# Row-tiled scores for small heads, softmaxes normalized before they are turned, and joined factor ones in a 12-stage decoder kernel

## The chip, the cores and the metric

The kernel runs on all 8 NeuronCores of one Trainium2 chip. Each core takes 4 of the 32 batch items (a "token block" t below is one item: 128 positions by 128 features) and all weights. Nothing is exchanged between cores. The metric is the device time in microseconds of the slowest core, lower is better.

## The reference

Twelve layers run one after another on `x` of 32 x 128 x 128; each is `x = _layernorm(x + layer(x))`. The stages that matter here:

```
# l0x, cross attention over ctx (77 keys), 16 heads of 8, with a mask
scores = jnp.einsum('bhtd,bhsd->bhts', q, k) / np.sqrt(Hd)
attn = jax.nn.softmax(jnp.where(context_mask[:, None, None, :], scores, neg_inf), axis=-1)
out = jnp.einsum('bhts,bhsd->bthd', attn, v).reshape(B, T, D) @ Wp + bp
# l2x, the same with a bias: attn = softmax(q.k + attn_bias); x @ proj_w.T + proj_b
# l1a, windowed self attention, 16 heads of 64; l1x, gated cross attention, 16 heads of 64
weights = jax.nn.softmax(scores, axis=-1); ob = weights @ v
# l3x, two attentions of 8 heads of 16 by factors, then a small MLP, with three layer norms
A = einsum('bhsd,bhse->bhde', softmax(K / SCALE, axis=-1), V)
Bm = einsum('bhsd,bhde->bhse', softmax(Q / SCALE, axis=-1), A)
y = _ln(y + _mhla(y, y, y, ..., masked=True), g1, b1)
y = _ln(y + _mhla(y, mem, mem, ..., masked=False), g2, b2)
y = _ln(y + ffn, g3, b3)
```

The order of the stages is l0a, l0x, l0f, l1a, l1x, l1f, l2a, l2x, l2f, l3a, l3x, l3f.

## The kernel before, in words

Every stage is written as small generator programs, one for each engine and each lane (or each token block). A `yield` ends a step. The table `ORDER` names, for each engine, which program takes its next step; so it fixes the instruction order of each engine by hand, across stages too. Work of two lanes (lane p holds blocks p and p + 2) and of neighbouring stages is interleaved that way. Engines meet only at semaphores (`wait_ge`, `then_inc`). PSUM is 8 banks of 512 fp32 columns, 4 for each lane.

`small_head_attention` (l0x, l2x). A block's keys are spread by GpSimd (line 527): `kspread` holds, for each of the 16 heads, a copy of the 77 keys that is zero outside the 8 rows of that head, so that a matmul over all 128 rows gives one head's scores: 16 x 77 = 1232 columns. They come in three chunks of 6, 6 and 4 heads into banks 1, 2 and 0 (line 597), each followed in l0x by a bf16 matmul with the mask penalties (line 599). VectorE takes the maxima by chunk (line 737; in l2x it adds the bias first, line 732), ScalarE takes 16 exponentials (line 700), TensorE turns them (line 610), ScalarE copies them (line 708), TensorE multiplies by the values in 32-column tiles (line 627). The product with the output weights (line 648) of block t - 2 is issued after the scores of block t.

`wide_head_attention` (l1a, l1x soft; l3a linear). After the exponentials (line 1317) TensorE turns them (line 1183), ScalarE copies them (line 1324), and TensorE multiplies by the values (line 1193). Meanwhile the normalizers go their own way: VectorE sums (line 1420) and inverts, GpSimd spreads them to 64 columns each (line 1100), TensorE turns them (line 1205, 8 transposes a block), ScalarE copies (line 1335), and VectorE multiplies the two (line 1428), which the output matmuls (line 1238) wait for.

`FactorHeads` in `factor_transformer` (l3x). Four blocks run side by side. Queries and keys are separate tiles: VectorE masks, takes maxima, subtracts (lines 2045 to 2056), ScalarE takes exponentials, VectorE sums, inverts and multiplies each (lines 2066 to 2070). After each of the three layers VectorE adds the residual from PSUM (line 2213), and at the end `y + x` (line 2248).

Start. All loads are issued by SyncE (line 2428), in the order ident, x, the three weights of l0a, cols, rows, const, cT, mask, wide, weights of l0x and later ones. `split_rows` cuts the seven bias rows into three bf16 parts on VectorE: first row 0 (lines 2467 to 2477, before any stage), then the other six in one step (`constants`). The bias matmul of l0a (line 2400) waits for row 0.

## Time and profile before

| | before |
|---|---|
| time, median of 3 runs | 504.92 us (491.19 to 521.94) |
| the profiled execution, device time | 488.27 us |
| its span on the slowest core (core 5) | 486.5 us; the others 478.5 to 482.7 |
| busy: TensorE / VectorE / ScalarE / GpSimd | 402.5 / 331.6 / 230.5 / 132.9 us |
| chain that ended last | PE 61%, DVE 18%, ACT 12%, issue 5% |
| mean granted TensorE clock, cores 0 to 7 | 0.889 (core 5) to 0.931 |

Stages end, by the last write to `x` in the timeline of core 5, at about 34 (l0a), 73 (l0x), 106 (l0f), 171 (l1a), 238 (l1x), 261 (l1f), 278 (l2a), 313 (l2x), 360 (l2f), 419 (l3a), 469 (l3x) and 484 us (l3f). No one engine bounds the whole: a change is worth what it takes from the stretch it stands in.

### The profile page before, as it was taken

Reading aid. Unit: us, or ns where it says so; the run is one execution under the profiler, and the core shown is the slowest. Engines: PE = TensorE matmul, PEld = TensorE weight load, DVE = VectorE, ACT = ScalarE, POOL = GpSimd, SP = SyncE. Lnnn points to the kernel's source line nnn. Section 1 sums busy time; section 2 is a strip of 40 time slices with the busy share of each in tenths; the row PEclk is TensorE's granted clock in tenths of the full one; section 3 lists DMA queues with packets and bytes.
Section 4 is the critical chain, followed back from the end, with each engine's and each line's share of the span. In section 5 each row is a group of like instructions: output and inputs, shape, how many; then the busy total and the mean of one; then the engine's idle time right before and its main releaser. Section 6 shows DMA issues by size and latency. Waiting matters only on the chain.

```text
span 486.5 us, 8464 instructions; the slowest of 8 cores (478.5 to 486.5 us)
## 1 busy us (share of the span) xinstructions
PE 402.5 (83%) x2920; PEld 317.6 (65%) x2920; DVE 331.6 (68%) x962; ACT 230.5 (47%) x666; POOL 132.9 (27%) x235
## 2 busy tenths in 40 slices
PE   3469789989999899998477697899999998687645
PEld 2236468867887787876256455689888988565313
DVE  2989847755656645479985668475657466899686
ACT  1328755368758467586232379842212213224232
POOL 4234120120335315434572433200000020112333
PEclk9669955999999999999755989999999999989655
DMA  7704000012000020000150060130021000000000
GB/s 171 255 8 92 1 0 2 1 58 118 2 1 0 2 82 1 1 1 2 40 212 1 0 260 2 44 131 1 0 67 36 1 1 1 1 0 1 1 0 22
DMA packets 10128, 19.75 MB, mean 41 GB/s; under 512 B 2502, under 2 KB 6534, under 8 KB 9574
## 3 DMA queue, kind: packets, MB, share of 16 engines
q1 hardware_dynamic: 10086, 19.22, 12.5%
q8 instruction: 23, 0.38, 0.3%
q14 instruction: 19, 0.16, 0.1%
HBM read 18.95 MB, written 0.26 MB: 40 GB/s over the span
## 4 chain that ended last, share of the span: by engine, by line
PE 61%; DVE 18%; ACT 12%; issue 5%; SPq 1%; DMA 1%; DVEq 1%; POOL 1%; POOLq 0%; ACTq 0%
PE bank L861 5%; PE bank L1136 4%; PE bank L1146 4%; PE bank L1126 4%; PE bank L1238 4%; PE bank L849 4%; PE bank L850 4%; PE bank L1167 3%; PE bank L597 3%; PE bank L1218 3%; PE bank L610 2%; ACT l1a_e L1317 2%; PE bank L1156 2%; ACT l0x_e L700 1%; SPq L2428 1%
## 5 line engine op out<-in xcount | busy, mean ns | idle before, releaser
L943 DVE TENSOR_TENSOR l2f_h<-l2f_sg,bank 128x256 f32<-128x256 f32 x32 | 12.9, 417 | 17.8 <-ACT l2f_sg L894 17.7
L894 ACT ACTIVATE l2f_sg<-bank 128x256 f32<-128x256 f32 x32 | 11.4, 383 | 23.6 <-PE bank L850 23.5
L849 PE MATMUL bank<-l2f_xT,l2f_w_l2f_w 128*128 128x256 f32 x64 | 19.4, 384 | 0.1
L861 PEld LDWEIGHTS bank<-l2f_w_l2f_w,l2f_h 128*128 128x128 f32 x128 | 17.6, 191 | 2.5 <-issue 0.9
L1317 ACT ACTIVATE l1a_e<-bank,l1a_top 128x128 f32<-128x128 f32 x64 | 17.6, 404 | 3.2 <-DVE l1a_top L1412 3.2
L850 PE MATMUL bank<-l2f_xT,l2f_w_l2f_w 128*128 128x256 f32 x64 | 19.0, 379 | 0.0
L861 PE MATMUL bank<-l2f_w_l2f_w,l2f_h 128*128 128x128 f32 x128 | 18.5, 277 | 0.4 <-DVE l2f_h L943 0.4
L1414 DVE TENSOR_TENSOR l3a_w<-bank,w_const 128x512 f32<-128x512 f32 x16 | 10.0, 684 | 11.4 <-PE bank L1167 11.4
L700 ACT ACTIVATE l2x_e<-l2x_e,l2x_top 128x77 f32<-128x77 f32 x64 | 16.9, 355 | 0.9 <-DVE l2x_top L737 0.8
L1317 ACT ACTIVATE l1x_e<-bank,l1x_top 128x77 f32<-128x77 f32 x64 | 14.6, 372 | 5.1 <-DVE l1x_top L1412 5.1
L527 POOL TENSOR_TENSOR l0x_kspread<-l0x_kT,w_const 128x1232 f32<-128x1232 f32 x4 | 9.2, 2297 | 25.4 <-ACT l0x_kT L679 25.4
L1677 POOL TENSOR_SCALAR l3a_n_ve<-l3a_n_mv 128x1 f32<-128x1 f32 x4 | 0.9, 224 | 53.0 <-DVE l3a_n_mv L1660 53.0
L1412 DVE TENSOR_REDUCE l1a_top<-bank 128x4 f32<-128x512 f32 x16 | 10.2, 680 | 7.0 <-PE bank L1172 6.9
L1218 PE MATMUL bank<-l3a_v,l3a_w 128*128 128x65 f32 x128 | 14.9, 275 | 0.1
L1218 PEld LDWEIGHTS bank<-l3a_v,l3a_w 128*128 128x128 f32 x128 | 14.6, 192 | 0.3 <-issue 0.3
L700 ACT ACTIVATE l0x_e<-bank,l0x_top 128x77 f32<-128x77 f32 x64 | 14.3, 355 | 0.8 <-DVE l0x_top L737 0.8
L1309 ACT ACTIVATE l3a_v<-bank 128x512 f32<-128x512 f32 x8 | 4.7, 598 | 20.4 <-PE bank L1146 20.4
L527 POOL TENSOR_TENSOR l2x_kspread<-l2x_kT,w_const 128x1232 f32<-128x1232 f32 x4 | 9.0, 2260 | 15.8 <-ACT l2x_kT L679 15.8
L850 PEld LDWEIGHTS bank<-l2f_xT,l2f_w_l2f_w 128*128 128x128 f32 x64 | 12.2, 190 | 1.6
L1677 POOL TENSOR_SCALAR l2f_res_ve<-l2f_res_mv 128x2 f32<-128x2 f32 x2 | 0.5, 232 | 44.0 <-DVE l2f_res_mv L1660 44.0
L597 PE MATMUL bank<-l0x_kspread,l0x_q 128*128 128x462 f32 (+1 forms) x24 | 11.7, 573 | 0.4 <-DVE l0x_q L755 0.3
L1428 DVE TENSOR_TENSOR l1a_oT<-bank,l1a_oT 128x512 f32<-128x512 f32 x8 | 5.5, 689 | 9.3 <-ACT l1a_oT L1335 8.7
(526 smaller groups left out, 1271.5 us busy)
## 6 DMA issues: line engine op xcount, KB each, us to landing
l2x_fb<-in_fside SPq DMA_DIRECT2D x4, 616.0 KB, 7.4
l2f_w_l2f_w<-in_l2f_w SPq DMA_DIRECT2D x1, 2048.0 KB, 8.5
w_l1a_qkv<-in_l1a_qkv SPq DMA_DIRECT2D x1, 1536.0 KB, 9.7
l1x_w_l1x_wkv<-in_l1x_wkv SPq DMA_DIRECT2D x1, 1024.0 KB, 6.3
l2f_w_l2f_w<-in_l2f_w SPq DMA_DIRECT2D x1, 1024.0 KB, 10.5
l1f_w_l1f_wide<-in_l1f_wide SPq DMA_DIRECT2D x1, 960.0 KB, 4.6
w_l1a_out<-in_l1a_out SPq DMA_DIRECT2D x1, 512.0 KB, 11.1
w_l1f_w<-in_l1f_w SPq DMA_DIRECT2D x2, 256.0 KB, 10.9
```

The source lines that it names most:

```text
L527: pool.tensor_tensor(kspread[:, p], kT[:, p, :].unsqueeze(1).to_broadcast([P, HEADS, S2]), core.mask_h8.unsqueeze(2).to_broadcast([P, HEAD ...
L597: last = pe.matmul(out, q[:, p, :], kspread[:, p, h0:h1, :], start=True, stop=not masked)
L700: last = act.activation(e[:, p, h, :], src, ACT.Exp, bias=top[:, p, h:h + 1])
L849: pe.matmul(pg(c, p)[0:m, :], wg, res.xT[:, p, :], start=True, stop=True)
L850: pe.matmul(pu(c, p)[0:m, :], wu, res.xT[:, p, :], start=True, stop=True).then_inc(hidden_done[p], 1)
L861: last = pe.matmul(ybank(y, p)[:, b * D:(b + 1) * D], h[:, p, c % buffers, b * T:(b + 1) * T], w, start=(k == 0 and b == 0), stop=(k == le ...
L1126: last = pe.matmul(bank[p][Q[half]][:, (c % 4) * T:(c % 4 + 1) * T], wq[:, c * 128:(c + 1) * 128], xT[:, p, :], start=True, stop=True)
L1136: last = pe.matmul(bank[p][KB[half]][:, (c % 4) * K:(c % 4 + 1) * K], wk[:, c * 128:(c + 1) * 128], src, start=True, stop=True)
L1146: pe.matmul(bank[p][V[half]][0:K, :], src, wv[:, half * 512:(half + 1) * 512], start=True, stop=True).then_inc(v_done, 1)
L1218: last = pe.matmul(bank[p][OB[c]][:, (h - h0) * (HD + 1):(h - h0 + 1) * (HD + 1)], w[:, p, place[h], :], v[:, p, h, :], start=True, stop=True)
L1238: last = pe.matmul(bank[p][Y][:, 0:D], (oT[:, p] if soft else oT)[:, c, :], wo[:, c, :], start=(c == 0), stop=(c == 7 and not bias_row))
L1317: last = act.activation(e[:, p, h, :], scores_in(p, c)[:, h - h0, :], ACT.Exp, bias=top[:, p, h:h + 1])
```

## The change

It does five things, and the table `ORDER` is written anew for all engines.

1. Small heads: the keys are spread over 4 heads' width only (308 columns; head h in rows 8h to 8h+7, column group h mod 4). Four matmuls with 32 rows each, one per 32-row tile of the array, write chunk c into bank c. All four banks must be free for it: the wait for the copy of the output (`y_ready`) is added, `output(t - 2)` is issued ahead of `scores(t)`, and `keys(t + 2)` waits for the exponentials of block t, since bank 3 now holds scores. There are four chunks in place of three.
2. Soft wide heads: VectorE sums, inverts and multiplies the exponentials chunk by chunk, before they are turned. GpSimd's spreading, the transposes of the normalizers and VectorE's multiply of the output are gone; ScalarE copies the output in place of the normalizers.
3. l3x: queries and keys lie side by side and go through maxima, subtraction, exponential and normalization as 128 x 256; the causal mask is added by a bf16 matmul; residuals are added on TensorE by an identity matmul into the same bank; `x + b3` is made by GpSimd ahead of time and takes the place of the last bias and of `y + x`.
4. Loads: ScalarE issues cols, row 0, cT, const, the other rows, mask and wide before its program; SyncE issues x and the weights.
5. `split_rows` yields between its steps, so the six other rows are cut in pieces among the work of l0a.

The diff, cut to its core (the new `ORDER`, and the counts that follow from four chunks, are left out):

```diff
 
-CHUNKS = [(0, 6), (6, 12), (12, 16)]
...
-    kT, kspread = st.sb("kT", [P, LANES, S2]), st.sb("kspread", [P, LANES, HEADS, S2])
+    kT, kspread = st.sb("kT", [P, LANES, S2]), st.sb("kspread", [P, LANES, 4, S2])
...
+                pool.wait_ge(scores_done, count(t - LANES, 4, 3))
+            pool.tensor_tensor(kspread[:, p], kT[:, p, :].unsqueeze(1).to_broadcast([P, 4, S2]),
+                               core.mask_h4.unsqueeze(2).to_broadcast([P, 4, S2]), ALU.mult).then_inc(spread, 1)
...
+                pe.wait_ge(exped, count(u - LANES, 4, 3))
             pe.matmul(bank[p][KB][:, 0:S2], wk[:, :], core.cT[:, u, 0:S2], start=True, stop=True).then_inc(k_done, 1)
...
                 pe.wait_ge(pen_ready, 1)
+            pe.wait_ge(v_raw_ready, count(u))
+            if u >= LANES:
+                pe.wait_ge(rT_ready, count(u - LANES))
+                pe.wait_ge(oT_ready, count(u - LANES))
+
...
+
             for c, (h0, h1) in enumerate(CHUNKS):
-                out = bank[p][SCORE_BANK[c]][:, 0:(h1 - h0) * S2]
-                if c == 0 and u >= LANES:
-                    pe.wait_ge(rT_ready, count(u - 2))
-                if c == 2 and u >= LANES:
-                    pe.wait_ge(oT_ready, count(u - 2))
-                last = pe.matmul(out, q[:, p, :], kspread[:, p, h0:h1, :], start=True, stop=not masked)
-                if masked:
-                    last = pe.matmul(out, ones3[:, :], pen[:, u, :].unsqueeze(1).to_broadcast([KP, h1 - h0, S2]),
-                                     start=False, stop=True)
-                last.then_inc(scores_done, 1)
-                yield
+                rows = slice(TILE * c, TILE * (c + 1))
+                if c == Y and u >= LANES:
+                    pe.wait_ge(y_ready, count(u - LANES))
+                last = pe.matmul(bank[p][c][:, 0:4 * S2], q[rows, p, :], kspread[rows, p, :, :], start=True, stop=not masked)
+                if not masked:
+                    last.then_inc(scores_done, 1)
+            if masked:
+                for c in range(4):
+                    pe.matmul(bank[p][c][:, 0:4 * S2], ones3[:, :], pen[:, u, :].unsqueeze(1).to_broadcast([KP, 4, S2]),
+                              start=False, stop=True).then_inc(scores_done, 1)
+            yield
 
         def weigh(u):
-            pe.wait_ge(exped, count(u, 3, 2))
...
+            if t >= LANES:
+                output(t - LANES)
+                yield
             yield from scores(t)
-            if t >= LANES:
-                yield
-                output(t - LANES)
...
-            if soft:
-                yield
-
-                pool.wait_ge(inverted, count(t))
-                for k in range(2):
-                    pairs, of = whole[:, p, 4 * k:4 * k + 4, :], rinv[:, p, 8 * k:8 * k + 8]
-                    last = pool.tensor_copy(pairs.rearrange("p f (a d) -> p (f a) d" if cross else "p f (a d) -> p a f d", a=2),
-                                            of.unsqueeze(2).to_broadcast([P, 8, HD]) if cross else
-                                            of.rearrange("p (a f) -> p a f", a=2).unsqueeze(3).to_broadcast([P, 2, 4, HD]))
-                last.then_inc(spread, 1)
             yield
             n2.pool_rstd(pool, p, count(t))
...
-                pe.wait_ge(exped, count(t, NC, max(chunk_of(4 * c + 3), EB[c])))
+                pe.wait_ge(e_ready, count(t, NC, chunk_of(4 * c + 3)))
...
-                if half == 0:
-                    yield
-                    pe.wait_ge(spread, count(t))
-                    for k in range(2):
...
-                        for at in range(4):
-                            last = pe.transpose(bank[p][RT[k]][:, at * T:(at + 1) * T], whole[:, p, 4 * k + at, :], core.ident)
-                        last.then_inc(r_turned, 1)
...
-                act.wait_ge(r_turned, count(t, 2, half))
-                act.activation(oT[:, p, 4 * half:4 * half + 4, :].rearrange("p c t -> p (c t)"), bank[p][RT[half]][:, :],
-                               ACT.Copy).then_inc(rT_ready, 1)
+                act.wait_ge(o_done, count(t, 2, half))
+                act.activation(oT[:, p, 4 * half:4 * half + 4, :].rearrange("p c t -> p (c t)"), bank[p][PV[half]][:, :],
+                               ACT.Copy).then_inc(oT_ready, 1)
 
...
-            dve.tensor_reduce(sums[:, p, :], e[:, p], AX.X, ALU.add).then_inc(summed, 1)
-            dve.wait_ge(summed, count(t))
-            dve.reciprocal(rinv[:, p, :], sums[:, p, :]).then_inc(inverted, 1)
-            for half in range(2):
-                yield
-                dve.wait_ge(rT_ready, count(t, 2, half))
-                dve.wait_ge(o_done, count(t, 2, half))
...
-                dve.tensor_tensor(heads, bank[p][PV[half]][:, :], heads, ALU.mult).then_inc(oT_ready, 1)
+        def normalize_weights(t):
...
+            for c, (h0, h1) in enumerate(CHUNKS):
+                if c:
+                    yield
+                dve.wait_ge(exped, count(t, NC, c))
+                dve.tensor_reduce(sums[:, p, h0:h1], e[:, p, h0:h1, :], AX.X, ALU.add).then_inc(summed, 1)
+                dve.wait_ge(summed, count(t, NC, c))
+                dve.reciprocal(rinv[:, p, h0:h1], sums[:, p, h0:h1]).then_inc(inverted, 1)
+                yield
+                dve.wait_ge(inverted, count(t, NC, c))
+                dve.tensor_tensor(e[:, p, h0:h1, :], e[:, p, h0:h1, :],
+                                  rinv[:, p, h0:h1].unsqueeze(2).to_broadcast([P, h1 - h0, K]), ALU.mult).then_inc(e_ready, 1)
...
+            last = pe.matmul(self.area(t, k)[0:rows, :], rhs, w[:, :], start=True, stop=not add_mask)
+            if add_mask:
+                pe.matmul(self.by_head(self.area(t, k)), self.core.identb[:, :],
+                          self.core.diagb[:, :].unsqueeze(1).to_broadcast([P, self.H, self.E]), start=False, stop=True)
...
-            last = pe.matmul(self.area(t, 0), self.rows[:, t, u, 0, :], self.wo[:, u, :],
-                             start=(u == 0), stop=(u == 1))
+            last = pe.matmul(self.area(t, 0), self.rows[:, t, u, 0, :], self.wo[:, u, :], start=False, stop=(u == 1))
         last.then_inc(self.y_done, 1)
...
+        act.wait_ge(self.low, n)
+        act.activation(self.qk[:, t].rearrange("p k d -> p (k d)"), self.qk[:, t].rearrange("p k d -> p (k d)"), ACT.Exp,
+                       scale=0.5).then_inc(self.exped, 1)
...
+        top, src = self.top[:, t, :], self.by_head(self.pair(t))
+        dve.tensor_reduce(top, src, AX.X, ALU.max).then_inc(self.top_ready, 1)
+        dve.wait_ge(self.top_ready, n)
+        dve.tensor_tensor(self.both(t), src, top.unsqueeze(2).to_broadcast([P, 2 * self.H, self.E]), ALU.subtract).then_inc(self.low, 1)
...
+    def dve_normalize(self, dve, t):
+        n, tot = t + 1, self.tot[:, t, :]
+        dve.wait_ge(self.exped, n)
+        dve.tensor_reduce(tot, self.both(t), AX.X, ALU.add).then_inc(self.summed, 1)
+        dve.wait_ge(self.summed, n)
+        dve.reciprocal(tot, tot).then_inc(self.inverted, 1)
+        dve.wait_ge(self.inverted, n)
+        dve.tensor_tensor(self.both(t), self.both(t), tot.unsqueeze(2).to_broadcast([P, 2 * self.H, self.E]), ALU.mult).then_inc(self.ready, 1)
...
+        pool.tensor_tensor(xb[:, t], core.x[:, t:t + 1, :], w["b3x"].unsqueeze(1), ALU.add).then_inc(xb_ready, 1)
...
+        pe.matmul(area(t, 0), core.ident, y[:, t, 0, :], start=True, stop=False)
+        pe.matmul(area(t, 0), zT[:, t, :], w["l3x_d2"][:, :], start=False, stop=True).then_inc(f_done, 1)
...
 
-        def add(k, before, ready):
+        def moments(k, ready):
             dve.wait_ge(ready, n)
-            dve.tensor_tensor(s[:, t], area(t, 0).unsqueeze(1), before, ALU.add).then_inc(y_summed[k], 1)
-            dve.wait_ge(y_summed[k], n)
...
+            norms[k].dve_moments(dve, t, n, area(t, 0).unsqueeze(1))
 
         def scale(k):
-            norms[k].dve_centre(dve, t, n, s[:, t], s[:, t], w[f"g{k + 1}"]).then_inc(y_centred[k], 1)
+            norms[k].dve_centre(dve, t, n, s[:, t], area(t, 0).unsqueeze(1), w[f"g{k + 1}"]).then_inc(y_centred[k], 1)
             dve.wait_ge(y_centred[k], n)
+            if k == 2:
+                dve.wait_ge(xb_ready, n)
...
+    x, beside, late = core.first_loads[:2], core.first_loads[2:4], []
+    core.load(core.cT[:, :, 0:S2], core.dram["cT"], "ctx", beside)
+    beside += core.first_loads[4:]
+    core.load(core.rows[:, 1:, :], core.dram["rows"][:, 1:, :], "const", beside)
...
-    return early + core.stages[1].loads + late
+    return x + core.stages[0].loads + core.stages[1].loads + late, beside
...
         last.then_inc(cast, 1)
+        yield
         dve.wait_ge(cast, n + 2)
...
+            for tile, dram, group in beside:
+                act.dma_start(tile, dram).then_inc(core.loaded[group][0], 16)
             core.run("scalar", act)
 
```

Three places of the order. First VectorE at the start of the program, before the change (the rows after the small first split, where six bias rows are cut and then l0a's q, k, v are clipped):

```order
L2487 CAST identb<-w_ident 128x128
L2488 CAST bandb<-w_const 128x128
L2467 CAST bias_parts<-w_rows 96x768
L2472 TENSOR_TENSOR w_rows<-w_rows,bias_parts 32x768 x2
L2477 CAST bias_parts<-w_rows 32x768 x2
L2472 TENSOR_TENSOR w_rows<-w_rows,bias_parts 32x768
L2477 CAST bias_parts<-w_rows 32x768
L433 TENSOR_SCALAR l0a_q_60<-l0a_q_58 128x256
L435 TENSOR_SCALAR l0a_k_61<-l0a_k_59 128x256
```

and after it:

```order
L2477 CAST identb<-w_ident 128x128
L2478 CAST bandb<-w_const 128x128
L2479 CAST diagb<-w_const 128x16
L2453 CAST bias_parts<-w_rows 96x768
L2459 TENSOR_TENSOR w_rows<-w_rows,bias_parts 32x768 x2
L436 TENSOR_SCALAR l0a_q_60<-l0a_q_58 128x256
L438 TENSOR_SCALAR l0a_k_61<-l0a_k_59 128x256
L440 TENSOR_SCALAR l0a_v_62<-bank 128x256
L436 TENSOR_SCALAR l0a_q_60<-l0a_q_58 128x256
L438 TENSOR_SCALAR l0a_k_61<-l0a_k_59 128x256
L440 TENSOR_SCALAR l0a_v_62<-bank 128x256
L443 TENSOR_SCALAR l0a_s_64<-l0a_s_63 128x256
```

The clips of l0a's q, k and v now stand after the first three pieces of the split; the other three pieces come later.

Second, TensorE in l0x, around the scores of block 2, before:

```order
L627 MATMUL bank<-l0x_eT,l0x_v 32x128 x4
L597 MATMUL bank<-l0x_kspread,l0x_q 128x462
L599 MATMUL bank<-l0x_pen,l0x_ones_95 128x462
L597 MATMUL bank<-l0x_kspread,l0x_q 128x462
L599 MATMUL bank<-l0x_pen,l0x_ones_95 128x462
L597 MATMUL bank<-l0x_kspread,l0x_q 128x308
L599 MATMUL bank<-l0x_pen,l0x_ones_95 128x308
L610 MATMUL bank<-w_ident,l0x_e 77x128 x16
L627 MATMUL bank<-l0x_eT,l0x_v 32x128 x8
L648 MATMUL bank<-l0x_w_l0x_wp,l0x_oT 128x128
```

and after:

```order
L619 MATMUL bank<-w_ident,l0x_e 77x128 x8
L657 MATMUL bank<-l0x_w_l0x_wp,l0x_oT 128x128
L636 MATMUL bank<-l0x_eT,l0x_v 32x128 x4
L604 MATMUL bank<-l0x_kspread,l0x_q 128x308 x4
L609 MATMUL bank<-l0x_pen,l0x_ones_95 128x308 x4
L636 MATMUL bank<-l0x_eT,l0x_v 32x128 x4
L644 MATMUL bank<-w_ident,w_x 128x128
L645 MATMUL bank<-l0x_w_l0x_wv,w_cT 77x128
```

The three full-height score matmuls with their penalties became one group of four tiles and one group of four penalties, and the output matmul with the weights `wp` moved from behind them to ahead of them.

Third, VectorE in l1a, from the sums of block 0 on, before:

```order
L1660 BN_AGGR l1a_n_mv<-l1a_n_bn 128x2
L1412 TENSOR_REDUCE l1a_top<-bank 128x4 x2
L1420 TENSOR_REDUCE l1a_sums<-l1a_e 128x16
L1422 RECIPROCAL l1a_rinv<-l1a_sums 128x16
L1412 TENSOR_REDUCE l1a_top<-bank 128x4 x2
L1428 TENSOR_TENSOR l1a_oT<-bank,l1a_oT 128x512 x2
L1685 TENSOR_SCALAR l1a_xn<-w_x,l1a_n_mv,l1a_n_rstd 128x128
L1656 BN_STATS l1a_n_bn<-w_x 128x6
```

and after:

```order
L1643 BN_AGGR l1a_n_mv<-l1a_n_bn 128x2
L1405 TENSOR_REDUCE l1a_sums<-l1a_e 128x4
L1407 RECIPROCAL l1a_rinv<-l1a_sums 128x4
L1410 TENSOR_TENSOR l1a_e<-l1a_e,l1a_rinv 128x512
L1405 TENSOR_REDUCE l1a_sums<-l1a_e 128x4
L1407 RECIPROCAL l1a_rinv<-l1a_sums 128x4
L1410 TENSOR_TENSOR l1a_e<-l1a_e,l1a_rinv 128x512
L1405 TENSOR_REDUCE l1a_sums<-l1a_e 128x4
L1407 RECIPROCAL l1a_rinv<-l1a_sums 128x4
```

One sum, one reciprocal and two multiplies of the output became, per block, four times a sum, a reciprocal and a multiply of 128 x 512 exponentials.

## Rows read from the trace of the kernel before

**Rows 1.** Busy time by engine in six stretches, one for each stage or group touched.
```profile
core 5: us, PE busy (x) PEld busy (x) DVE busy (x) ACT busy (x) POOL busy (x), PEclk, DMA share, GB/s
12.00:34.00 22.00, 11.28 (x41) 6.91 (x41) 19.70 (x48) 5.79 (x18) 6.98 (x7) 0.61 0.45 143
34.00:73.00 39.00, 33.82 (x263) 22.55 (x261) 29.33 (x85) 28.11 (x98) 10.63 (x17) 0.84 0.15 31
106.00:171.00 65.00, 62.13 (x574) 50.33 (x573) 37.06 (x69) 44.74 (x134) 20.62 (x31) 1.00 0.09 34
171.00:238.00 67.00, 60.16 (x511) 50.00 (x509) 44.10 (x104) 43.61 (x127) 26.64 (x46) 1.00 0.05 16
278.00:313.00 35.00, 29.39 (x252) 19.77 (x253) 25.04 (x61) 28.74 (x94) 10.65 (x17) 0.95 0.23 91
419.00:469.00 50.00, 33.03 (x157) 22.99 (x158) 42.32 (x170) 13.82 (x50) 13.66 (x34) 0.81 0.00 1
```

**Rows 2.** Timeline of the start: start us, us, engine, line, operation, [idle before].
```profile
5.04 0.69 PE L311 MATMUL bank<-w_ident,w_x 128*128 128x128 f32 x2 [5.04 <-DMA w_x<-in_x]
...
9.60 0.23 DVE L2460 CAST ident<-w_ident 128x128 f16<-128x128 f32 x1 [7.70 <-DMA w_rows<-in_rows]
...
11.65 0.23 DVE L2487 CAST identb<-w_ident 128x128 bf16<-128x128 f32 x1
...
11.68 0.28 PE L2400 MATMUL bank<-bias_parts,pick 96*128 96x256 bf16 x1 [2.48 <-DVE bias_parts L2477]
...
12.51 1.91 DVE L2472 TENSOR_TENSOR w_rows<-w_rows,bias_parts 32x768 f32<-32x768 f32 x2
...
17.17 0.29 DVE L433 TENSOR_SCALAR l0a_q<-l0a_q 128x256 f16<-128x256 f32 x1
```

**Rows 3.** DMA issues: name, queue, count, KB each, median us from issue to landing.
```profile
w_const<-in_const SPq DMA_DIRECT2D x1, 279.0 KB, 6.2
```

**Rows 4.** Timeline of TensorE in stage l2x: the matmuls of one block each.
```profile
279.17 4.03 PE L597 MATMUL bank<-l2x_kspread,l2x_q 128*128 128x462 f32 x6 [0.48 <-DVE l2x_q L755]
...
288.53 2.28 PE L597 MATMUL bank<-l2x_kspread,l2x_q 128*128 128x462 f32 x6
...
292.49 0.65 PE L627 MATMUL bank<-l2x_eT,l2x_v 96*32 96x128 f32 x16
```

**Rows 5.** Chain that ended last, by line, over 278 to 313 us (l2x).
```profile
by line: PE bank L597 17.5%; DVE l2x_sums L742 11.6%; ACT l2x_e L700 11.5%; DVE l2x_e L732 10.5%; DVE l2x_top L737 8.8%; ACT l2x_eT L708 5.5%; issue 3.9%; PE bank L627 3.8%; ACT L894 3.7%; ACT L897 3.7%; DVE l2x_rinv L746 3.5%; PE bank L642
```

**Rows 6.** Chain pieces in stage l1a, in order of time: start us, us, what.
```profile
112.58 1.09 PE bank L1167 x16
113.68 0.54 PE bank L1172 x2
```

**Rows 7.** Chain piece in stage l0x: one penalty matmul of 462 columns.
```profile
36.33 0.21 PE bank L599
```

**Rows 8.** Groups by line and form, 106 to 171 us: xcount | busy us, mean ns.
```profile
L1205 PE MATMUL bank<-w_ident,l1a_qT 128*128 128x128 f32 x32 | 4.4, 279 | 0.7 <-POOL l1a_qT L1100 0.6
...
L1420 DVE TENSOR_REDUCE l1a_sums<-l1a_e 128x16 f32<-128x2048 f32 x4 | 9.1, 2271 | 0.0
...
L1428 DVE TENSOR_TENSOR l1a_oT<-bank,l1a_oT 128x512 f32<-128x512 f32 x8 | 5.5, 689 | 9.3 <-ACT l1a_oT L1335 8.7 <-PE bank L1193 0.4 <-issue 0.2
...
L1100 POOL COPY l1a_qT<-l1a_rinv 128x512 f32<-128x512 f32 x8 | 4.7, 612 | 10.4 <-DVE l1a_rinv L1422 10.4
```

**Rows 9.** Groups of VectorE by line and form, 419 to 469 us (l3x).
```profile
L2080 DVE STREAM_TRANSPOSE l3x_rows<-bank 128x256 f32<-128x256 f32 x14 | 5.4, 424 | 0.7 <-PE bank L2011 0.6
...
L2213 DVE TENSOR_TENSOR l3x_s<-bank,l3x_y 128x128 f32<-128x128 f32 x8 | 2.3, 287 | 2.8 <-PE bank L2176 2.5 <-PE bank L2018 0.2
...
L2070 DVE TENSOR_TENSOR l3x_q<-l3x_q,l3x_tot 128x128 f32<-128x128 f32 x6 | 1.8, 292 | 0.2
...
L2068 DVE RECIPROCAL l3x_tot<-l3x_tot 128x8 f32<-128x8 f32 x8 | 1.6, 203 | 0.3
...
L2066 DVE TENSOR_REDUCE l3x_tot<-l3x_q 128x8 f32<-128x128 f32 x6 | 1.6, 269 | 0.0
```

281 lines of the change are left out of this document (124 added, 157 removed).

## The prediction

> **What bounds the kernel now.** First the page's share of the chain that ended last: TensorE 61%, VectorE 18%, ScalarE 12%. That mean hides unlike stages, so the second view is busy time by stretch [rows 1]. Read from it, for each stretch, how near each engine comes to its length. In l1a TensorE is busy 62.1 of 65 us and in l1x 60.2 of 67, at a granted clock of 1.00: these two are TensorE's. In l3x VectorE is busy 42.3 of 50 us and TensorE 33.0: that one is VectorE's. From 12 to 34 us (rest of l0a) VectorE is busy 19.7 of 22 us, TensorE 11.3 at a granted clock of 0.61. l0x and l2x lie between: TensorE 33.8 of 39 and 29.4 of 35, ScalarE 28.1 and 28.7. The third view is the timeline of the start [rows 2]; the fourth the chain of l2x, where the score matmuls of line 597 are the largest piece, 17.5% of 35 us, 6.1 us [rows 5].
>
> **Start.** VectorE first gets data at 9.60, after 7.7 us idle for the bias rows, while `x` was there for TensorE at 5.04; the bias matmul then runs at 11.68 after 2.48 us idle; and VectorE works on the split of the other rows from 11.65 until l0a's q is clipped at 17.17, 5.5 us [rows 2]. After the change the small loads have ScalarE's queue and leave at once, so I let row 0 land with `x`, at about 5.1. The small split took 9.60 to 11.65, 2.05 us, and ends at 7.2. `const` took 6.2 us to land [rows 3]; fourth on its queue, issued near 2.3, it lands near 8.5. Then come two casts, the first cast of the rows and the 1.91 us of line 2472, 12.51 + 1.91 - 11.65 = 2.8 us of work, and a small cast of 0.2: q is clipped near 11.5, 5.6 us sooner. TensorE does not hold it: it reached the bias at 11.68 - 2.48 = 9.2. What is put off (the rest of 5.5 us, about 2.6) must still be done before 73 us on a VectorE that is 90% busy until 34. Bounds: 2 us, if the put-off pieces and slower landings (the DMA queues were 0.45 busy even in 12 to 34 us) eat the rest [rows 1], and 5.6. VectorE's own earlier beginning, 9.6 - 5.1 = 4.5, is the value I take: **-4.5**. ScalarE's seven issues are hidden: it is idle until `x` has landed and been turned.
>
> **Small heads, l0x and l2x.** A block's six score instructions take 2.28 us at the full clock level (2.4 GHz) and 4.03 at the lower one (1.2) [rows 4]. The trace has no 32-row tile. Bounds from the nearest rows: no overlap, 4 x 308 columns are the same 1232, 2.28 us; full overlap, a quarter, 0.57. Other tiles show how near it comes: four 32-column tiles do 16 instructions of 128 columns in 0.65 us [rows 4]; 64-row pairs do 16 in 1.09 [rows 6], while the scores cost 2.28 / 2464 = 0.93 ns for a column of an instruction. 2048 columns would be 1.9 us: so 1.7 times faster for two tiles, 2.9 for four. 2.28 / 2.9 = 0.79; saved 1.5 a block, two thirds. On the chain that is 0.66 x 6.1 = 4.0 us in l2x, and as much in l0x, with the same four blocks and a busier TensorE. What is added: a fourth chunk costs VectorE one more fixed part. From 128 columns at 292 ns and 256 at 424 [rows 9] the fixed part is about 160 ns, 0.65 us for four blocks in l0x, and twice that in l2x, where the bias is added by chunk too, at 25.0 of 35 us mostly beside ScalarE. The wait for `y_ready` puts one output matmul and its copy ahead of block t's scores; queued behind it on TensorE is the other lane, which goes on being fed by its own exponentials. Of these and of the switches below I let 0.5 reach the chain: **-3.5 in each stage**, bounds 0 and 6. GpSimd's spreading falls to a quarter and is worth nothing more: the keys are made a block ahead.
>
> The pieces show what changing the tiling costs: two 512-column bf16 matmuls after a group of 64-row tiles take 0.54 us [rows 6], one of 462 columns 0.21 [rows 7], so 0.46 for two and 0.08 for the switch; eight switches are 0.6 us of TensorE in each stage. The Trainium skill (TensorEngine Tiling (Array Packing), Key Properties) says that a change of tiling mode drains TensorE; by that rule without a price each block would pay twice, and the trace agrees only so far as 0.08 us each.
>
> **Wide heads, l1a and l1x.** Gone are 32 transposes of line 1205 a stage, 4.4 us of a TensorE that is busy 96% and 90%, and eight GpSimd copies of 0.61 us [rows 8]. ScalarE keeps two copies of a block. VectorE before: 2.27 us of sums and two multiplies of 0.69, 3.65 a block. After: four sums of 2.27 / 4 = 0.57, four reciprocals of 0.20 [rows 9], four multiplies of 128 x 512 at 0.69, 5.8 a block. That is 8.7 us more in l1a, 37.1 to 46 of 65: hidden behind TensorE. l1x has 77 keys to 128, about 60% of that. The new wait is TensorE's for `e_ready`: the first chunk of a block is late by 0.57 + 0.20 + 0.69 = 1.5 us, in which the other lane's projections run; what is queued behind is ScalarE's copy of the weights. At the far end the output no longer waits for sums, GpSimd, transposes, copy and multiply. I take four fifths of 4.4: **-3.5 in each stage**, bounds 0 (the wait eats it) and 6 (the tail's 1.4 us of multiplies too).
>
> **l3x.** Of VectorE per block, before: first attention five instructions before the exponentials, second four, two normalizations of six, and 3 + 1 additions: 25 of about 0.27 (reductions 269, multiplies 292, reciprocals 203, adds 287 ns [rows 9]), 21 x 0.283 + 4 x 0.203 = 6.75 us. After: eight of 256 columns at 0.42 (the 256-column transposes cost 424) and two reciprocals of 0.2: 3.8. Saved 2.95, in four blocks 11.8 of 42.3 us. Added: three identity matmuls a block and one bf16 mask on a TensorE with 17 us to spare, and one GpSimd addition made before it is wanted. What is late next is the blocks' own chain through TensorE, ScalarE and GpSimd. Bounds: half, 5.9, if that chain bounds the second half of the stage, and 11.8. Between, nearer to VectorE's share 42.3 / 50 in the stage but not all: **-8.5**.
>
> **Sum.** 4.5 + 3.5 + 3.5 + 3.5 + 3.5 + 8.5 = 27 us off the profiled execution's 488.3 (span 486.5 and 1.8 around it): **461 us**. The median of the three runs shown, 504.9, stands 3.4% above that execution and their spread is 31 us; my number is for an execution like the profiled one.
>
> **Rivals.** *The small heads give nothing*: TensorE is quicker, but ScalarE (28.7 of 35 us) and VectorE bound l0x and l2x, or the tiles run one after another: 461 + 7 = 468. For it: ScalarE's share; against it: 6.1 us of line 597 on the chain. The Trainium skill (TensorEngine Tiling (Array Packing), PSUM Bottleneck) warns of just that, that after a fourfold TensorE speedup the emptying of PSUM may bound. *The wide stages give nothing*: TensorE waits for VectorE at each block, 468, and if none of the 1.5 us is covered in eight blocks, 12 more, 480. Against: VectorE at 70% there. *Little comes of it*: start 2, l3x 5.9, all else 0: 480. *Slower*: in l1a and l1x the new waits break up TensorE's work so that the granted clock falls to the lower level, as in the thinner stretch 12 to 34 us (0.61) [rows 1]. Each us of TensorE's work there costs one more; from 468 it takes 30 us, a quarter of the 122 us busy in the two stages, to pass 498, and a third gives 508. Against: the other lane fills the waits.
>
> **Chances.** Forecast: 0.62, own range 447 (all high ends: 5.6 + 12 + 12 + 11.8 = 41.4) to 473 (12 us worse: start and l3x at their low ends, 5.1, and half of the small and wide heads' 14). Small heads nothing 0.10; wide stages nothing 0.08; little 0.12; slower 0.08. Faster by over 2% (below 478.5; 2% is about what can be told from no change) is the first three: 0.80; within 2% 0.12; slower 0.08. To leave out no more than 2 in 10 the range goes from 446 to 486, which takes in the second, third and fourth case, with some 6 us above the last for what a single execution may differ.
>
> **What would show it.** l0a's q clip near 11.5 us and l0x done 4 us sooner plus its own gain. The four score tiles of a block within 0.8 us, not 2.3. l1a near 61 us with VectorE at 46 busy, and few waits of TensorE for line 1410's multiply. l3x near 41 us with VectorE near 31 busy. The prediction is wrong if TensorE waits long for `e_ready`, if its granted clock falls below 1.00 in l1a or l1x, or if l0x and l2x keep their length with a faster score group.

## The result and the profile after

The changed kernel takes 469.9 us (median of 4 runs, 468.2 to 472.7), the kernel before 498.1 in the same comparison (4 runs, 488.2 to 521.9). The ratio is 0.960, with a 95% interval of 0.950 to 0.971: faster. A second comparison of the same two gave 0.974 (0.966 to 0.982), which alone would leave open whether it is 2%. Executions of one kernel fall into a faster and a slower state; the ratios are of the faster ones alone, and so are all profiles shown. The profiled execution took 468.2 us, where the prediction made its sum against the 488.3 us of before: 20.1 us less in place of 27. Part of the 20.1 is chance: in the profiled execution of before, core 5 took 486.5 us and the other seven 478.5 to 482.7. By the median of the cores, in the table below, the kernel is 17.2 us shorter.

The page of the kernel after, its totals, then its chain that ended last:

```profile
PE 385.4 (83%) x2904; PEld 307.6 (66%) x2904; DVE 332.3 (71%) x967; ACT 230.7 (49%) x658; POOL 114.3 (25%) x223
...
PE 66%; DVE 18%; ACT 7%; issue 5%; DMA 1%; POOL 1%; DVEq 0%; SPq 0%; POOLq 0%; ACTq 0%
```

Busy time by stretch, for the stretches of [rows 1] (now earlier and of other lengths):

```profile
core 7: us, PE busy (x) PEld busy (x) DVE busy (x) ACT busy (x) POOL busy (x), PEclk, DMA share, GB/s
...
12.00:32.00 20.00, 10.48 (x49) 6.59 (x48) 15.95 (x44) 5.90 (x20) 3.66 (x7) 0.67 0.40 136
32.00:72.00 40.00, 33.15 (x278) 23.25 (x279) 35.01 (x98) 29.05 (x97) 7.61 (x17) 0.80 0.12 31
102.00:166.00 64.00, 61.24 (x564) 49.73 (x564) 47.76 (x106) 44.94 (x135) 18.11 (x27) 1.00 0.12 34
166.00:223.00 57.00, 49.59 (x433) 41.80 (x433) 43.12 (x116) 40.45 (x119) 21.71 (x36) 1.00 0.06 18
262.00:299.00 37.00, 29.31 (x254) 20.79 (x255) 24.02 (x64) 27.27 (x89) 7.59 (x17) 0.82 0.27 87
407.00:451.00 44.00, 34.85 (x192) 24.74 (x192) 36.11 (x126) 14.75 (x46) 14.43 (x36) 0.90 0.00 1
```

Against [rows 1] three things are to be seen. l1x is 57 us where it was 67, with 10.6 us less TensorE work in it. l3x has 6.2 us less of VectorE. And l0x and l2x, where the score matmuls were made quicker, did not get shorter: in l2x TensorE is as busy as before (29.3 us), and its granted clock stands at 0.82, not 0.95.

How long a stage is was read as the time from the last write to `x` of the stage before to its own last write. Single executions differ by some us, and so do the cores of one execution, so the table has the median of the eight cores of the profiled execution (the start of the last row of VectorE's timeline that writes `x` counts as the end of a stage):

| stretch | before | after | change | predicted |
|---|---|---|---|---|
| start to the end of l0a | 33.7 | 31.2 | -2.5 | -4.5 |
| l0x | 37.0 | 39.4 | +2.4 | -3.5 |
| l0f | 29.8 | 31.3 | +1.5 | 0 |
| l1a | 65.7 | 63.7 | -2.0 | -3.5 |
| l1x | 66.4 | 57.0 | -9.4 | -3.5 |
| l1f | 22.7 | 23.6 | +0.9 | 0 |
| l2a | 16.9 | 14.7 | -2.2 | 0 |
| l2x | 35.0 | 37.0 | +2.0 | -3.5 |
| l2f and l3a | 106.0 | 106.3 | +0.3 | 0 |
| l3x | 49.3 | 42.7 | -6.6 | -8.5 |
| l3f | 14.8 | 13.4 | -1.4 | 0 |
| last write | 477.4 | 460.2 | -17.2 | -27 |

So most of the gain is l1x's and l3x's, and the small heads of l0x and l2x, for which 7 us were forecast, cost 4.4 (2.2 with what l2a gained). The tiles of a first block are what was predicted. The timeline of TensorE after has its four tiles (two instructions each) at the full clock level in 0.80 us, where 0.79 was worked out, and those of the second block at the lower level in 1.41. But the third and fourth blocks of l2x take 1.38 to 1.40 us though the clock is at its full level:

```profile
256.46 0.80 PE L604 MATMUL bank<-l2x_kspread,l2x_q 32*128 32x308 f32 x8
...
262.59 0.79 PE L651 MATMUL bank<-l2x_xT,l2x_w_l2x_wq 128*128 128x128 f32 x2 [3.19 <-DVE w_x L337]
263.86 1.41 PE L604 MATMUL bank<-l2x_kspread,l2x_q 32*128 32x308 f32 x8 [0.48 <-DVE l2x_q L764]
...
272.94 0.46 PE L657 MATMUL bank<-l2x_w_l2x_wp,l2x_oT 128*128 128x128 f32 x2 [0.57 <-DVE l2x_oT L760]
273.32 1.39 PE L604 MATMUL bank<-l2x_kspread,l2x_q 32*128 32x308 f32 x8
...
282.68 1.38 PE L604 MATMUL bank<-l2x_kspread,l2x_q 32*128 32x308 f32 x8
```

In these two the fourth tile waits for `y_ready`: the output matmul of line 657 has written into its bank, ScalarE copies that out (line 729, 273.60 to 273.88), and the fourth tile starts at 273.93, 0.6 us behind the first. All eight cores show it. In l0x the third block takes 0.86 and the fourth 1.32 to 1.34.

### The profile page after: what moved, and what is told of

Same layout as the page of the kernel before. It is cut to its first block, busy times and chain, and to the rows that moved or that the text cites. A ratio compares the mean times of both kernels' runs of the same rounds, so it can differ in the third digit from the quotient of the medians.

```text
span 466.3 us, 8429 instructions; the slowest of 8 cores (462.3 to 466.3 us)
## 1 busy us (share of the span) xinstructions
PE 385.4 (83%) x2904; PEld 307.6 (66%) x2904; DVE 332.3 (71%) x967; ACT 230.7 (49%) x658; POOL 114.3 (25%) x223
## 4 chain that ended last, share of the span: by engine, by line
PE 66%; DVE 18%; ACT 7%; issue 5%; DMA 1%; POOL 1%; DVEq 0%; SPq 0%; POOLq 0%; ACTq 0%
PE bank L870 5%; PE bank L1123 5%; PE bank L1133 5%; PE bank L1143 5%; PE bank L858 4%; PE bank L859 4%; PE bank L1220 4%; PE bank L1164 4%; PE bank L1203 3%; PE bank L619 2%; PE bank L1181 2%; PE bank L1191 2%; PE bank L604 2%; PE bank L636 2%; DMA l0a_w_l_wv<-in_l_wv 1%
## 5 line engine op out<-in xcount | busy, mean ns | idle before, releaser
L952 DVE TENSOR_TENSOR l2f_h<-l2f_sg,bank 128x256 f32<-128x256 f32 x32 | 12.9, 418 | 15.1 <-ACT l2f_sg L903 15.0
L859 PE MATMUL bank<-l2f_xT,l2f_w_l2f_w 128*128 128x256 f32 x64 | 19.8, 393 | 0.0
L858 PE MATMUL bank<-l2f_xT,l2f_w_l2f_w 128*128 128x256 f32 x64 | 19.7, 391 | 0.0
L709 ACT ACTIVATE l2x_e<-l2x_e,l2x_top 128x77 f32<-128x77 f32 x64 | 16.9, 352 | 1.5 <-DVE l2x_top L746 1.4
L1299 ACT ACTIVATE l1x_e<-bank,l1x_top 128x77 f32<-128x77 f32 x64 | 14.7, 351 | 4.3 <-DVE l1x_top L1394 4.3
L709 ACT ACTIVATE l0x_e<-bank,l0x_top 128x77 f32<-128x77 f32 x64 | 14.7, 355 | 2.7 <-DVE l0x_top L746 2.7
L1203 PE MATMUL bank<-l3a_v,l3a_w 128*128 128x65 f32 x128 | 14.9, 275 | 0.1
L619 PE MATMUL bank<-w_ident,l2x_e 128*77 128x128 f32 x64 | 12.1, 355 | 2.4 <-ACT l2x_e L709 2.3
L1376 DVE COPY l1x_v<-bank 77x512 f32<-77x512 f32 x8 | 5.5, 688 | 11.6 <-PE bank L1143 11.6
L619 PEld LDWEIGHTS bank<-w_ident,l2x_e 128*77 128x77 f32 x64 | 10.7, 208 | 3.7 <-ACT l2x_e L709 3.1
L1410 DVE TENSOR_TENSOR l1a_e<-l1a_e,l1a_rinv 128x512 f32<-128x512 f32 x16 | 11.1, 695 | 0.6
L870 PE MATMUL bank<-l0f_w_l0f_wd,l0f_h 128*128 128x128 f32 x64 | 10.0, 303 | 1.3 <-DVE l0f_h L952 1.0
L1405 DVE TENSOR_REDUCE l1a_sums<-l1a_e 128x4 f32<-128x512 f32 x16 | 10.8, 674 | 0.4 <-ACT l1a_e L1299 0.3
```

Source lines behind the costliest of these rows:

```text
L619: last = pe.transpose(bank[p][c][0:S2, j * T:(j + 1) * T], e[:, p, 4 * j + c, :], core.ident)
L709: last = act.activation(e[:, p, h, :], src, ACT.Exp, bias=top[:, p, h:h + 1])
L858: pe.matmul(pg(c, p)[0:m, :], wg, res.xT[:, p, :], start=True, stop=True)
L859: pe.matmul(pu(c, p)[0:m, :], wu, res.xT[:, p, :], start=True, stop=True).then_inc(hidden_done[p], 1)
L870: last = pe.matmul(ybank(y, p)[:, b * D:(b + 1) * D], h[:, p, c % buffers, b * T:(b + 1) * T], w, start=(k == 0 and b == 0), stop=(k == le ...
L1203: last = pe.matmul(bank[p][OB[c]][:, (h - h0) * (HD + 1):(h - h0 + 1) * (HD + 1)], w[:, p, place[h], :], v[:, p, h, :], start=True, stop=True)
```

## The experiments

The time of a whole run is given first, then the stages (medians of eight cores, as in the table). All were set beside the kernel before on their own chip.

**The changed kernel again**, for the spread of all that follows.

> The changed kernel again, to have its stage lengths on the chip of the next three. Both theories: 468 to 472 us, 0.95 to 0.97 of the kernel before; l2x (last write of l2a to last write of l2x) near 37 us with a granted TensorE clock of 0.82 to 0.84 in it, l0x near 40 us.

Measured: 473.4 us (465.9 in the profiled execution), ratio 0.974 (0.966 to 0.982), both a little above what was expected. No stage is off by more than 0.5 us from the table (l0x 39.9, l2x 36.9, last write 460.0). Lengths of stages repeat far better than total times, and verdicts below go by them.

**Tiles undone alone.** Full-height matmuls over keys that are spread over all 16 heads, with the new banks, waits and order:

```diff
-kspread = st.sb("kspread", [P, LANES, 4, S2])
+kspread = st.sb("kspread", [P, LANES, HEADS, S2])
-last = pe.matmul(bank[p][c][:, 0:4 * S2], q[rows, p, :], kspread[rows, p, :, :], ...)
+last = pe.matmul(bank[p][c][:, 0:4 * S2], q[:, p, :], kspread[:, p, h0:h1, :], ...)
```

> The changed kernel with its scores made full height again (128 rows, keys spread over all 16 heads' width), in the same banks, with the same waits and the same order. Only the tiling is undone. Theory A (a lighter TensorE is granted the lower clock level more of the time in l2x, which gives the gain of the tiles back): the granted clock in l2x rises from 0.83 towards 1.00, l2x stays within 1 us of 37 although TensorE has 1.5 us more a block at full clock, and the whole is within 2 us of the changed kernel. Theory B (the tiles gain what was predicted, 1.5 us a block on the chain, and the new waits for whole banks eat it): undoing the tiles costs 4 us in l2x and 4 in l0x, whole 476 to 480.

Measured: 492.2 us. l0x 45.8 (+6.4), l2a 20.2 (+5.5), l2x 41.9 (+4.9), start 34.5 (+3.3), last write 482.5: 22.3 us later. Without its tiles the new kernel's last write comes 5.1 us later than that of the one before (477.4). The undoing also makes GpSimd's product four times as wide again, which an experiment below takes apart. Tiles and product together are worth more than the 7 us forecast; something else in the new small heads takes it all back.

**Work for TensorE in l2x**: six identity matmuls a block once the bias has been added.

```diff
+            pe.wait_ge(bias_added, count(u, 4, 3))
+            for _ in range(6):
+                pe.matmul(bank[p][2][:, 384:512], core.ident, core.x[:, u, :], start=True, stop=True)
```

> The changed kernel with six matmuls of the identity (128 x 128 fp32, 1.3 us at the full level) put in for each block of l2x while TensorE waits for the exponentials, into columns that nothing reads. Theory A: the granted clock in l2x rises (0.9 or more), the transposes behind become shorter, and l2x gets 1 to 3 us shorter though work was added. Theory B: the clock does not matter; l2x stays or gets up to 3 us longer.

Measured: 474.2 us, ratio 0.976 (0.967 to 0.985). l2x 41.7, 4.7 us longer; its clock did not rise on most cores (0.79 to 0.83 on seven). Neither theory had that: no rise of the clock, and a stage that is longer by more than 3 us. Put there, the fill (10 us of TensorE) seems to delay what is wanted; it says nothing for or against the clock yet.

**Only GpSimd's product at full width**, the tiles kept:

```diff
-kT[:, p, :].unsqueeze(1).to_broadcast([P, 4, S2]), core.mask_h4...
+kT[:, p, :].unsqueeze(1).to_broadcast([P, HEADS, S2]), core.mask_h8...
-last = pe.matmul(..., q[rows, p, :], kspread[rows, p, :, :], ...)
+last = pe.matmul(..., q[rows, p, :], kspread[rows, p, h0:h1, :], ...)
```

> The changed kernel with four 32-row tiles on TensorE as they are, and only GpSimd's product back to its full width of 16 heads (1232 columns, 2.3 us in place of 0.70; each tile reads the 308 columns of its own heads). With full-height matmuls as well (run before this one) l0x was 6.0 us and l2x 4.7 us longer. Theory A, that loss was TensorE's (24 matmuls of 308 columns, some 0.25 us each, 5.9 us a stage): here l0x and l2x grow by under 1.5 us each. Rival B, it was GpSimd's, since the keys of block t + 2 now wait for the exponentials of block t and the product for them: l0x and l2x grow by 3 to 6 us each.

Measured: 478.8 us, ratio 0.988 (0.974 to 1.002). l0x +1.5, l2x +1.2 and l2a +4.9 (19.6 us); last write 9.4 us later. So of the 22.3 us above 9.4 come with GpSimd's product and 12.9 with TensorE's matmuls (l0x 4.9, l2x 3.7, the rest mostly at the start and in l2f). For l0x and l2x that is theory A; l2a neither theory named. In it the product is made for l2x's first blocks, between l2a's own work (timelines of this run, then of the changed kernel):

```profile
254.44 2.27 POOL L529 TENSOR_TENSOR l2x_kspread<-l2x_kT,w_const 128x1232 f32<-128x1232 f32 x1
254.73 2.31 DVE L337 TENSOR_SCALAR w_x<-l2a_r,l2a_res_mv,l2a_res_rstd 128x128 f32<-128x128 f32 x2
256.93 0.45 PE L644 MATMUL bank<-w_ident,w_x 128*128 128x128 f32 x1 [2.68 <-DVE w_x L337]
...
261.12 2.25 POOL L529 TENSOR_TENSOR l2x_kspread<-l2x_kT,w_const 128x1232 f32<-128x1232 f32 x1 [2.31 <-ACT l2x_kT L688]
```

```profile
252.47 0.70 POOL L529 TENSOR_TENSOR l2x_kspread<-l2x_kT,w_const 128x308 f32<-128x308 f32 x1
252.74 0.78 DVE L337 TENSOR_SCALAR w_x<-l2a_r,l2a_res_mv,l2a_res_rstd 128x128 f32<-128x128 f32 x2
253.41 0.31 PE L644 MATMUL bank<-w_ident,w_x 128*128 128x128 f32 x1 [1.15 <-DVE w_x L337]
...
255.92 0.70 POOL L529 TENSOR_TENSOR l2x_kspread<-l2x_kT,w_const 128x308 f32<-128x308 f32 x1 [0.98 <-ACT l2x_kT L688]
```

The two products are 3.1 us longer than in the changed kernel, but what reaches the end goes by VectorE. Its write of `x` (line 337) takes 0.34 us by itself; the first one, running beside the wide product, takes 1.5 to 2.2 us on the eight cores and ends with the product, though it reads nothing of it. Most other instructions of VectorE beside such a product keep their length; a copy (line 755, 0.25 us) is stretched like the write. TensorE waits for that write (2.68 us idle), and behind the gap the granted clock falls: over l2a it is 0.50 to 0.65 on seven cores, with 18.6 to 19.9 us, and 0.81 on core 7, with 16.1 us; in the changed kernel it is 0.80 to 0.85, with a median of 14.7. So about 1.4 of the 4.9 is there without the fall of the clock, and the rest goes with it; the two were not tried apart. In the kernel before, the same write stood beside the same wide product and took 2.3 to 2.4 us on all eight cores. That is the size of the 2.2 us that l2a gained; that it is the cause was not tried alone.

**Keys of l2x earlier**: they wait for the bias additions only.

```diff
-                pe.wait_ge(exped, count(u - LANES, 4, 3))
+                pe.wait_ge(bias_added if biased else exped, count(u - LANES, 4, 3))
```

> The changed kernel, where in l2x alone TensorE's keys of block t + 2 wait only until the bias has been added to the scores of block t (then bank 3 is free), and no longer for its exponentials. In the changed kernel the keys' matmul runs at 265.64 and 274.97 us, just behind waits for exponentials, and TensorE, GpSimd and the next scores follow it. Theory A, this wait is a good part of what took the tiles' gain back in l2x (37.0 us as the median of the cores, 35.0 before the change): l2x 1 to 2.5 us shorter, near 465 us in all. Rival B, the keys are early enough and the clock or ScalarE's exponentials bound l2x: no stage moves by more than 0.5 us.

Measured: 472.8 us, ratio 0.967 (0.958 to 0.977). l2x 37.9 as the median, 0.9 longer and not shorter, 35.5 to 41.0 on single cores. So theory A falls: the wait of the keys is not what holds l2x. But the cores of this one execution differ more than the kernels do, and with them their granted clock. Two of its cores over their l2x:

```profile
259.90:295.40 35.50, 28.55 (x254) 19.97 (x255) 24.10 (x64) 27.36 (x90) 7.62 (x17) 0.86 0.24 90
```

```profile
263.30:302.00 38.70, 31.74 (x253) 22.43 (x254) 24.12 (x65) 27.23 (x90) 7.59 (x17) 0.73 0.23 83
```

VectorE, ScalarE and GpSimd did the same to 0.13 us; at 0.86 the stage took 35.5, at 0.73 38.7. The mean clock is not the whole of it, as the longest l2x, 41.0 us on core 5, had 0.75.

**The gap filled**: eight identity matmuls where TensorE idled 3.19 us ahead of line 651.

```diff
         def project(u):
+            if biased and u == 1:
+                pe.wait_ge(bias_added, count(0, 4, 3))
+                for _ in range(8):
+                    pe.matmul(bank[0][2][:, 384:512], core.ident, wq[:, :], start=True, stop=True)
```

> The changed kernel with eight identity matmuls of 128 columns (0.28 us each at the full clock level) on TensorE in the gap of 3.2 us ahead of the queries of l2x's second block (259.4 to 262.6 us), where it waits for l2a's last write; their result is not used. After that gap the granted clock is 0.50 until 267 us, and the four score tiles take 1.41 us, not 0.80. Theory A, the clock that falls behind such gaps is what takes part of the gain back: the clock stays at 1.00 behind the filled gap and l2x gets 1 to 3 us shorter. Rival B, the clock falls all the same or later, or the time is set by VectorE's writes and ScalarE's exponentials: l2x the same within 0.5 us, or longer by what the fill delays (up to 1).

Measured: 474.1 us, ratio 0.963 (0.948 to 0.978). l2x as the median 37.8, but 34.5 on two cores (at 0.95 and 0.89), 40.8 on two others (at 0.77, where three cores took 37.7 to 37.8 at 0.76 to 0.77). Busy time in stretches of 5 us, of the changed kernel's core 7:

```profile
262.00:267.00 5.00, 3.56 (x17) 2.40 (x18) 2.46 (x8) 2.45 (x10) 0.33 (x1) 0.50 0.00 0
...
282.00:287.00 5.00, 3.49 (x18) 2.62 (x19) 4.25 (x14) 4.61 (x20) 1.64 (x4) 0.81 1.03 302
```

and of this kernel's core 2, then core 0, in the same stretches:

```profile
262.00:267.00 5.00, 3.61 (x36) 2.73 (x36) 3.38 (x10) 3.55 (x14) 0.70 (x1) 1.00 0.00 0
...
282.00:287.00 5.00, 3.94 (x24) 3.21 (x24) 4.86 (x14) 4.60 (x19) 1.80 (x6) 0.66 0.89 364
287.00:292.00 5.00, 4.12 (x59) 3.07 (x59) 3.13 (x7) 4.51 (x12) 0.30 (x1) 1.00 0.01 5
```

```profile
262.00:267.00 5.00, 2.82 (x20) 1.98 (x20) 3.24 (x10) 3.52 (x15) 1.03 (x3) 0.90 0.02 3
...
282.00:287.00 5.00, 3.78 (x19) 3.25 (x17) 4.60 (x13) 4.61 (x18) 1.75 (x5) 0.61 1.01 290
287.00:292.00 5.00, 4.31 (x33) 2.63 (x35) 3.67 (x7) 3.89 (x12) 1.74 (x4) 0.50 0.63 257
```

Behind the filled gap the clock is higher on both, 1.00 and 0.90 in place of 0.50, and on all eight cores the second block's tiles take 0.80 us, not 1.41. In the changed kernel l2x begins on every core with a stretch at the lower level; here three cores have none there, and on five it is half as long and comes later. So theory A's first half holds in the main. Core 2 then keeps its clock but for one dip, 0.95 over its l2x and 34.5 us; on core 0 it falls at 283 and stays down until 297, and its l2x takes 37.7 us. Nothing is gained on the whole, as the clock falls later on most cores; that this is by the later gaps was not tried.

**The split of the six bias rows in one piece again.**

```diff
-        yield from split_rows(core, dve, slice(1, len(ROWS)), 5, core.filled)
+        for _ in split_rows(core, dve, slice(1, len(ROWS)), 5, core.filled):
+            pass
+        for _ in range(4):
+            yield
```

> The changed kernel with the split of the six other bias rows in one piece again, ahead of l0a's clips on VectorE. The changed kernel's l0a ends at 31.2 us as the median of the cores, before the change 33.7, and with the loads all on SyncE 29.5. Theory A, the start's gain comes from the pieces: l0a ends 2.5 to 3 us later, near 34, of which l0x gives back under 1. Rival B, what VectorE puts off is missing later, so that the pieces are worth nothing in the end: l0a later by 2.5 us, but l0x shorter by as much, its end within 0.7 us of the changed kernel's 70.6 (median of the cores).

Measured: 472.8 us, ratio 0.966 (0.956 to 0.977). l0a ends at 31.7, 0.5 us later, not 2.5. l0a's q is clipped at 16.16 and 16.91; in the changed kernel at 13.44 and 16.56. Both theories fall: the second clip, behind which the rest of l0a follows, hardly moves. It waits for ScalarE and TensorE (2.21 us idle ahead of it in the changed kernel), whose work comes late here, as the next experiment shows.

**The early loads issued by SyncE**, behind l0a's weights:

```diff
-    x, beside, late = core.first_loads[:2], core.first_loads[2:4], []
+    x, late = core.first_loads[:2], []
+    beside = list(core.first_loads[2:])
...
-    return x + core.stages[0].loads + core.stages[1].loads + late, beside
+    return x + core.stages[0].loads + beside + core.stages[1].loads + late, []
```

> The changed kernel with cols, row 0, const, cT, the other rows, mask and wide issued by SyncE behind l0a's weights and ahead of l0x's, as before; the order and the split in pieces stay. If the second queue brought the start's gain, l0a ends 2 us later than 31.5 and the whole is 2 us longer (470 to 472); if the split in pieces brought it, l0a ends within 0.5 us of 31.5 and the whole stays.

Measured: 469.2 us, ratio 0.966 (0.958 to 0.975). l0a ends at 29.5, 1.7 us sooner than with ScalarE's queue. TensorE's timeline at the start of the changed kernel:

```profile
6.00 1.12 PE L314 MATMUL bank<-w_ident,w_x 128*128 128x128 f32 x4 [6.00 <-DMA w_x<-in_x]
9.60 1.22 PE L378 MATMUL bank<-l0a_xT,l0a_w_l_wq 128*128 128x256 f32 x2 [2.49 <-DMA l0a_w_l_wv<-in_l_wv]
...
12.32 0.42 PE L2383 MATMUL bank<-bias_parts,pick 96*128 96x256 bf16 x1
```

and with the loads on SyncE:

```profile
4.88 1.11 PE L314 MATMUL bank<-w_ident,w_x 128*128 128x128 f32 x4 [4.88 <-DMA w_x<-in_x]
6.14 1.19 PE L378 MATMUL bank<-l0a_xT,l0a_w_l_wq 128*128 128x256 f32 x2
```

With the second queue `x` comes 1.1 us and the first projection 3.5 us later; that the small loads took the DMA engines from `x` and l0a's weights is the likely reading. Medians of the eight cores, from the kernel before to the changed one to this one: the second clip of q at 17.9, 16.2 and 14.7 us, and the rest of l0a behind it 16.0, 14.9 and 14.8. So the changed kernel without its second queue has a start that is 4.2 us shorter than before. Of the 1.7 us that this is ahead of the changed kernel nothing arrives: l0x takes 0.7 back, and the last write is at 461.3, 1.1 later than there.

**Weights of l1a not rounded**, VectorE's 24 instructions left out that run in l0x:

```diff
         for j, w in enumerate(rows):
-            dve.tensor_scalar(w, w, row_inv[:, j:j + 1], ROUND, ALU.mult, ALU.add)
+            if j == len(rows) - 1:
+                dve.tensor_scalar(w, w, row_inv[:, j:j + 1], ROUND, ALU.mult, ALU.add)
```

> The changed kernel without the 24 VectorE instructions that multiply and round l1a's query, key and value weights (0.21 us each, 5.0 us); they are left out, so l1a's numbers are other ones, and no instruction of l0x itself is touched. In the changed kernel they run in l0x, with two more sums of those weights that before ran in l0a, and VectorE is busy 35 of 39.4 us there (31 of 37.0 before). At the same granted clock (0.96) l0x is 38.2 us, and 36.3 before the change. Theory A, VectorE has become what bounds l0x, and what the start saved is paid there: l0x 2 to 5 us shorter (35 to 37.5 as the median of the cores). Rival B, the weights' work lies in VectorE's idle time, and l0x waits in its own chain (all four banks free, then scores, maxima, exponentials, transposes): shorter by under 1 us.

Measured: 472.1 us, ratio 0.967 (0.953 to 0.981). l0x 40.1. Two cores at one clock, over their l0x, this kernel's and the changed one's:

```profile
31.40:70.30 38.90, 29.84 (x278) 20.52 (x278) 30.18 (x72) 29.85 (x101) 7.61 (x17) 0.91 0.12 31
```

```profile
30.90:69.80 38.90, 29.87 (x278) 20.53 (x278) 34.88 (x96) 29.91 (x101) 7.61 (x17) 0.91 0.13 32
```

VectorE has 4.7 us less to do and the stage is as long, 38.9 us: the rounding lies in VectorE's idle time, as theory B has it. That l0x waits in its own chain is what is left of that theory, and is not shown by this.

**Transposes given back to l1a and l1x** (8 of 16 a block done twice):

```diff
+                    if j < 2:
+                        pe.transpose(bank[p][EB[c]][0:K, j * T:(j + 1) * T], e[:, p, 4 * c + j, :], core.ident)
                     last = pe.transpose(bank[p][EB[c]][0:K, j * T:(j + 1) * T], e[:, p, 4 * c + j, :], core.ident)
```

> The changed kernel with 8 of the 16 transposes of exponentials of each block in l1a and l1x done twice: 32 more transposes of 128 columns in a stage, the TensorE work (4.4 us a stage) that the change took out, and nothing for VectorE, ScalarE or GpSimd. The changed kernel's l1a is 63.7 us and its l1x 57.0. Theory A, TensorE bounds both stages (busy 61.1 of 63.8 and 49.7 of 57.0): l1a near 68 and l1x near 61, some 476 us in all. Rival B, in l1x the chain through VectorE and ScalarE bounds, and what l1x gained came from the shorter chain of the normalizers: l1a near 68, but l1x below 59.

Measured: 475.3 us, ratio 0.981 (0.970 to 0.993). l1a 65.8 (+2.1), l1x 59.3 (+2.3). The transposes cost less than I set, TensorE being busy 64.0 and 52.1 us over the two stages where it was 61.1 and 49.7; of what they cost, 2.9 and 2.4, nearly all shows in both stages. TensorE bounds both: theory A, with a smaller size. By that size the 64 transposes that the change took out are worth 4.4 us of the time of the two stages, not 8.8.

**Sums of exponentials twice** on VectorE in l1a and l1x:

```diff
+                dve.tensor_reduce(spare[:, p, h0:h1], e[:, p, h0:h1, :], AX.X, ALU.add)
                 dve.tensor_reduce(sums[:, p, h0:h1], e[:, p, h0:h1, :], AX.X, ALU.add).then_inc(summed, 1)
```

> The changed kernel with each chunk's sum of exponentials in l1a and l1x taken twice on VectorE (the first into a spare tile): 16 more of 0.67 us in l1a, 10.8 us, and 12 of 0.57 us in l1x, 6.8 us. Theory A, VectorE lies beside TensorE: it would be busy 58 of 64 us in l1a and 50 of 57 in l1x, and the stages grow by under 2 us each, the others not at all. Rival B, the chunk's way from exponentials over VectorE to the transposes is on the path: some 4 us or more in one of the stages, 475 us or more in all.

Measured: 482.0 us, ratio 0.993 (0.987 to 0.999). l1a 70.0 (+6.3), l1x 59.4 (+2.4): rival B. Waits of TensorE in l1a, in this kernel and in the changed one (us in total, times, longest):

```profile
PE bank L1182 <- DVE l1a_e L1412: 4.8, 5, 1.5
```

```profile
PE bank L1181 <- DVE l1a_e L1410: 0.2, 1, 0.2
```

In the changed kernel TensorE hardly waits for the product, but the cover is used up: of 10.8 us that VectorE gets on top in l1a 6.3 go to the end, though it is busy 56 of 71 us only.

**l3x undone alone**, in the new order; of the class `FactorHeads` and its block the lines of before stand again, as:

```diff
-        dve.tensor_reduce(tot, self.both(t), AX.X, ALU.add).then_inc(self.summed, 1)
+            m.dve_normalize(dve, t, 1)
+            m.dve_normalize(dve, t, 0)
```

> The changed kernel with the before's form of l3x (queries and keys apart in maxima, subtraction, exponential and normalization, sums of the residuals on VectorE), in the changed order. The changed kernel's l3x is 43.3 us, the before's 50.6. Theory A, VectorE's work is what bounds l3x: its 42 us in place of 31 to 36 come back onto the end, l3x 49 to 52 us, the other stages as they are, and about 475 to 478 us in all where the changed kernel's fast runs are 466 to 468. Rival B, the gain of 7.3 us came from the new order and the VectorE work saved is hidden: l3x below 46 us, under 470 in all.

Measured: 474.0 us, ratio 0.980 (0.967 to 0.994). l3x 48.9 (+6.2), the stages ahead of it the same to 0.5 us: theory A, at its low end. That part of the change, with TensorE's and GpSimd's share in it, is worth 6.2 us. The new order alone is not what shortened l3x.

## Why the prediction was right or wrong

The forecast was 461 us for an execution like the profiled one, and it came to 468.2, inside its range and faster as said. The sum was too large by 7 us against the two profiled executions, and by 10 against the medians of the table (-17.2 in place of -27); core 5 of before, slower than the others, makes the difference, and that is luck. It is luck too that the total is not further off: l0x and l2x together missed by 11.4 us, which l1x's gain and two stages that the sum left at nothing (l2a, l3f) partly made up. Three steps were wrong and not only mis-sized.

**Start: the failed step is "TensorE does not hold it: it reached the bias at 9.2".** With the second queue it reached it at 12.32. The first clip of q came at 13.44, not 11.5; the other rows' split waited for its load until 10.56, not 8.5; and the second clip came at 16.56, where before it was 17.92. Of the -4.5, -2.5 came. The step took TensorE's time from the old queue, and the second queue is what moved it: with the loads back on SyncE the projection begins at 6.14, the bias matmul runs at 10.04, and the start is 4.2 us shorter, near the forecast. The pieces bring 0.5 while TensorE is late; what they bring in that other arrangement was not tried. Of the -2.5, 1.7 is there at the second clip and some 1.0 comes behind it. There VectorE takes two sums of l1a's weights and one of the output's (0.94 twice and 1.21 us) after l0a, not in it; that this makes the 1.0 was not tried alone.

**Small heads: the size of the tiles was right, what reaches the end was wrong.** 0.80 us against 0.79 for a block, where nothing holds the fourth tile. (The 4.03 us that the prediction reads as the lower level's were not all at it: the granted clock was 0.98 over their last 0.6 us. The sum does not use them.) "I let 0.5 reach the chain" of the fourth chunk, the wait for `y_ready` and the order is the step that failed. The wait for `y_ready` alone holds the fourth tile 0.6 us in two of l2x's four blocks. With the tiles undone the new l0x is 8.8 us longer than the old (45.8 against 37.0) and the new l2x 6.9 (41.9 against 35.0): that is what four banks at once, the later keys, the order and the clock cost together, and the tiles with the narrower product pay 6.4 and 4.9 back. The rest divides so:
- The clock. For the old l2x all cores had 0.95 and 35.0 us. The new one takes 35.5 at 0.86, 37.0 at 0.82, and with the keys earlier 38.7 at 0.73; with the first gap filled, and so with eight matmuls more, 34.5 at 0.95 (and 34.5 at 0.89). By these, an estimate: at one clock it is 0.5 us shorter, not 3.5, and 2.5 us go with the clock. TensorE idles 3.19 us ahead of line 651 where it idled 1.95 before, and then its clock stays at the lower level (1.2 GHz) twice as long, 261.2 to 268.0 us on core 7 against 279.2 to 282.6 on core 5 before; on most cores it falls twice more within the stage, and before it did not. The transposes of line 619 take 12.1 us of TensorE and not the 7.8 of line 610 before. That the clock sets the length, and does not only go with it, is borne out by the filled gap on two cores and not on the others.
- In l0x the new kernel takes 38.2 us at 0.96, 38.9 at 0.91 and 39.9 at 0.80; the old one 36.3 at 0.95, 37.4 at 0.91. So 1.5 to 1.9 us are lost at one clock, and the rest of the 2.4 goes with the clock. The 1.5 to 1.9 are not the rounding of l1a's weights; the sums of those weights that moved into l0x and the fourth chunk's work on VectorE were not tried, and that it is the wait for all four banks is argued, not shown (the fourth tile is late in one block only here).

Two cores over their l0x, before the change (core 4), and after it (core 5 of the repetition):

```profile
33.40:69.60 36.20, 30.95 (x263) 20.62 (x261) 29.23 (x85) 27.96 (x98) 10.66 (x17) 0.95 0.13 34
```

```profile
30.60:68.80 38.20, 28.82 (x278) 19.92 (x278) 34.85 (x97) 30.02 (x101) 7.60 (x17) 0.96 0.15 32
```

TensorE has 2.1 us less to do and the stage is 2.0 longer. The rival *the small heads give nothing* is what happened, all 7 us of it and more, but not as it had it: the tiles do not run one after another, and the runs point to the clock and the new waits; ScalarE's share was not tried. That its number, 468, is also the time measured is chance. The Trainium skill (TensorE: Matmul & The Clock Gate, A second HAM failure mode: psum-queue depth-cycling) tells of a kernel that cycles through PSUM banks, in which short idle times between groups of matmuls let the clock swing between its two levels, at a cost in throughput. The prediction had not weighed that for these stages. The trace agrees that the clock swings, three times down in l2x on most cores; the gap ahead of the first fall is a wait for `x`, 3.19 us, and not for a bank. The prediction had feared the clock in l1a and l1x, where it stayed at 1.00.

**"GpSimd's spreading ... is worth nothing more" is the third wrong step.** It is worth 9.4 us in the new order, 4.9 of them in l2a, a stage whose own code the change leaves alone and that the sum left out. The reason given, that "the keys are made a block ahead", looks at when the product is wanted; what the traces show is that it stretches VectorE's write of `x` beside it, 0.34 us to 1.5 to 2.2, with the fall of the clock behind. It did so before the change too. The later keys are not it, as the run with earlier ones shows for l2x.

**Wide heads: the mechanism held, too low by 2 us.** l1a and l1x gave -11.4, and l0f and l1f beside them took 2.4 back, which leaves -9.0, not -7. That l1x has so much more of it than l1a goes with the order: l1a's first keys and values now run in l0f, and l1x's, with its first scores, in l1a (of TensorE's work for l1x 2.6 us ran ahead of its stage before, and 8.1 us after). TensorE's groups in l1a, after:

```profile
L1153 PE MATMUL bank<-l1x_kT,l1x_qT 128*128 128x154 f32 x16 | 2.3, 294 | 0.0
...
L1133 PE MATMUL bank<-w_cT,l1x_w_l1x_wkv 128*128 128x77 f32 x16 | 1.9, 272 | 0.0
L1143 PE MATMUL bank<-l1x_w_l1x_wkv,w_cT 128*77 128x512 f32 x4 | 1.9, 593 | 0.0
```

TensorE did bound both. But the -9.0 is not all the transposes': given back, as many cost 4.4 us, so some half of it comes from the order, the shorter way to the output, or both, which no run took apart. VectorE at 47.8 us (46 said; a chunk's sum took 0.67 us, not 0.57) stayed beside it. It is nearer to the path than "hidden" says, as the doubled sums show. Groups of VectorE in l1a, after:

```profile
L1410 DVE TENSOR_TENSOR l1a_e<-l1a_e,l1a_rinv 128x512 f32<-128x512 f32 x16 | 11.1, 695 | 0.6
L1405 DVE TENSOR_REDUCE l1a_sums<-l1a_e 128x4 f32<-128x512 f32 x16 | 10.8, 674 | 0.4 <-ACT l1a_e L1299 0.3
```

**l3x: the work was right, the part that reaches the end was mis-sized.** A block's normalizations were to take 3.8 us, eight of 0.42 and two of 0.2. The groups have 6 of 8 in the stretch:

```profile
L2045 DVE TENSOR_TENSOR l3x_qk<-l3x_qk,l3x_tot 128x256 f32<-128x256 f32 x6 | 2.5, 424 | 0.2
L2033 DVE TENSOR_TENSOR l3x_qk<-bank,l3x_top 128x256 f32<-128x256 f32 x6 | 2.5, 424 | 0.2
L2031 DVE TENSOR_REDUCE l3x_top<-bank 128x16 f32<-128x256 f32 x6 | 2.5, 414 | 0.0
L2041 DVE TENSOR_REDUCE l3x_tot<-l3x_qk 128x16 f32<-128x256 f32 x6 | 2.4, 397 | 0.0
...
L2043 DVE RECIPROCAL l3x_tot<-l3x_tot 128x16 f32<-128x16 f32 x6 | 1.5, 253 | 0.2
```

That is 2 x (424 + 424 + 414 + 397 + 253) ns, 3.8 us. VectorE's busy time in the stretch fell only from 42.3 to 36.1, not to 31: some of what was saved lay beside other instructions or ahead of the stretch. Over the whole trace the lengths of VectorE's instructions for l3x add up to 52.9 us before and 41.4 after, so 11.5 were saved where 11.8 were said. But VectorE's instructions overlap at their ends, and its busy time in the stage itself (last write to last write) fell by 7.4, from 42.8 to 35.4. The term that failed is thus the 11.8 set against the 42.3 us of busy time. The stage gave -6.6, near the low bound of 5.9, and 6.2 when undone alone.

## What to carry to other kernels

A faster instruction pays only with the waits that come with it: write down what its banks, its order and its earlier end on the queue cost in terms of their own, look at every block and not only at the first, and undo the fast part alone to see both. Where a stage is not one engine's, look at the granted clock of each core and compare at one clock: with TensorE's work made shorter there its first gap grew from 1.95 to 3.19 us, and more time at the lower level went with it. Look for instructions of one engine that take several times their usual length, and at what runs beside them: here GpSimd's product and VectorE's write of `x`, in a neighbouring stage.

## What the runs showed of the hardware

Four 32-row tiles of 308 columns with a bank each (two instructions per tile) took 0.80 us at the full clock level where 1232 columns at full height took 2.28: 2.9 times faster, as the four 32-column tiles let one guess. Where one of the four banks came free late, the group took 1.38 us. A write of 128 x 128 fp32 by VectorE (line 337, 0.34 us) beside a GpSimd product of 128 x 1232 took 1.5 to 2.4 us and ended with it, on every core; beside one of 128 x 308 it took at most 0.52. Filling most of an idle gap of 3.2 us raised the clock in the 5 us behind it to 0.90 and 1.00 on the two cores shown, in place of 0.50, but did not hold it through the stage. Cores running the same program in one execution had l2x at clocks from 0.73 to 0.86, and lengths from 35.5 to 41.0 us. A second DMA queue for the small loads brought VectorE's first instruction on loaded data from 9.60 (before) and 7.97 us (new order, one queue) to 6.05, and held up the loads of the other queue: the first projection began at 9.60 us and not at 6.14.
